# Eight warm-up matmuls, a later first mask, and another order of GpSimd's splits in the head of a graph-attention kernel

## The chip, the cores and the metric

The kernel runs on one core of a Trainium2 chip. The metric is the device time of one execution in microseconds (us); lower is better. Engines are named as in the profile: PE is TensorE's matrix multiply, PEld its weight load, DVE VectorE, ACT ScalarE, POOL GpSimd, SP SyncE, which here only issues DMAs.

## What is computed

```python
output = einsum('bni,io->bno', feature, weight)
q = einsum('bni,io->bno', feature, wq)
k = einsum('bni,io->bno', feature, wk)
alpha = einsum('bno,bmo->bnm', q, k)
alpha = maximum(alpha, 0.0) * (graph != 0)
alpha = softmax(alpha, axis=1)
y = x + einsum('bnm,bmo->bno', alpha, output)
y = (y - mean(y)) / sqrt(var(y) + 1e-5)      # over the last axis
```

There are 128 elements, each with 128 nodes of 512 float32 features, a 128x128 adjacency matrix and three shared 512x512 weights.

## The kernel before

**Number format.** A float32 operand is split into a high part, written by ACT as the rounded type fp32r, and a low part, the difference, made by POOL or DVE (`x_hi`/`x_lo`, `t_hi`/`t_lo`, `s_hi`/`s_lo`, `moving_hi`/`moving_lo`). One product is then three matmuls: high by high, high by low, low by high.

**Work.** The kernel forms M = Wq Wk^T once. Elements come in groups of four, one load `xT` of 1 MB to a group (`xT_raw`, one buffer; only group 1 has its own, `xT_raw1`). Groups form units: unit 0 is group 0, unit 1 is groups 1 and 2, unit 2 is groups 3 and 4, and so on. Unit 0's q = M x is multiplied out directly (`project`). In every later unit q is made by a seven-product scheme of 2x2 blocks: for j = 0 and 1 the products k = 1, 6, 7, 5, 4, 3, 2 (`PRODUCTS`), of blocks of x, of sums of blocks of x (T: `t_sum`, made by POOL's `sum_t`, high by ACT's and low by POOL's `split_t`, two parts to a group) and of blocks or sums of blocks of M (S). DVE adds the products up in `tmp` (`sum_u2`, `sum_u3`, `sum_u4`, `sum_c22`, ...), ACT splits the sums (`split_c`) and POOL makes the low parts, but for the last two of a unit, which DVE makes (`c_lo_late`). Then PE does for each element `left` (values), `right` (values and scores) and `attend`; DVE masks (`make_mask`, once a group; `mask_scores`), finds the maximum, and does residual and statistics; ACT the exponentials and the normalising (`normalise`); POOL one small power for each element (`inverse_deviation`, the tile `rstd`).

**Order.** Each engine has a queue written out by hand, with semaphores between the engines; an engine stops at its first wait. SP's queue is such a queue too. What matters for the head:

- PE: `WARM_UP` matmuls of no use on zeros (L341), then M (L346, L352), `project`, `left(0)`, `right(0)`, which waits for all four low parts of the first q (`q0_lo_done`, L486), the other elements of unit 0, then unit 1's products. k = 1, j = 0 waits for part 0 of `x_lo` of both groups (L392), k = 6 for part 0 of T_lo, k = 5 for part 1 of T_lo, k = 3 for part 1 of `x_lo`; for j = 1, k = 3 waits for `sum_u2(1, 1)` (L420), which waits for `copy_p1(1, 1)` on ACT. `right` of the unit's first element takes the chunks in the order 0, 2, 3, 1: chunk 0 waits for four POOL low parts, chunk 3 for six, chunk 1 for DVE's two (L449 to L453).
- SP: the load of group 3 into `xT_raw` waits until all of group 2 has been read from it:

```python
if g > 2:
    sp.wait_ge(x_hi_done, 2 * g)
    wait_x_lo(sp, g - 1, 1)
    sp.wait_ge(t_sum_done, 4 * (g - 1))
sp.dma_start(xT_raw[:, :, :, :].rearrange("p c e n -> p (c e n)"), xT[g, :, :]).then_inc(xT_loaded, 16)
```

- POOL in unit 0: T_lo of group 1, T sums of group 2, the four `s_lo`, then both parts of `x_lo` of group 2, both of its T_lo with a `rstd` behind each; in unit 1: `rstd`, T sums of group 3 (0 and 1), `rstd`, T sums (2 and 3), six low parts of q.
- ACT in unit 1: `copy_p1(1, 0)`, `normalise` twice, `split_x(3, 0)`, `normalise`, `split_c(1, 0, 22)`, `split_x(3, 1)`, `split_c` 21, `normalise`, `split_c` 12, `copy_p1(1, 1)`, `split_c` 11, and so on.

Of the kernel before, what the change touches and what calls it, by code (L numbers as in the profile page):

```python
# [13 lines left out]
PACK = 4  # L14
HALF = P // 2
EPS = 1e-5
WARM_UP = 6
RING = 7
COLS = 8
SCRATCH = 1024  # L20
# [11 lines left out]
def graph_attention_layernorm(  # L32
# [34 lines left out]
    with ExitStack() as ctx:  # L67
# [438 lines left out]
        def _(act):  # L506
# [78 lines left out]
            for u in range(LAST + 1):  # L585
                here = elements(u)
                if u == 0:
                    split_q0(0)
                    split_x(1, 0)
                    split_x(1, 1)  # L590
                    split_q0(1)
                    split_t(1, 0)
                    split_q0(2)
                    split_t(1, 1)
                    split_s(0)
                    split_s(1)
                    split_q0(3)
                    split_s(2)
                    split_s(3)
                else:  # L600
                    before = elements(u - 1)
                    more = u < LAST
                    copy_p1(u, 0)
                    normalise(before[-4])
                    normalise(before[-3])
                    if more:
                        split_x(2 * u + 1, 0)
                    normalise(before[-2])
                    split_c(u, 0, 22)
                    if more:  # L610
                        split_x(2 * u + 1, 1)
                    split_c(u, 0, 21)
                    normalise(before[-1])
                    split_c(u, 0, 12)
                    copy_p1(u, 1)
                    split_c(u, 0, 11)
                    split_c(u, 1, 22)
                    if more:
                        split_t(2 * u + 1, 0)
                    split_c(u, 1, 21)  # L620
                    split_c(u, 1, 12)
                    split_c(u, 1, 11)
                    if more:
                        split_t(2 * u + 1, 1)
                split_v(here[0])
                exponentials(here[0])
                split_probs(here[0])
                for e, E in enumerate(here[1:], 1):
                    if e >= 4:
                        normalise(here[e - 4])  # L630
                    exponentials(E)
                    split_probs(E)
                    split_v(E)
                    if u == 0 and e == 1:
                        split_x(2, 0)
                        split_x(2, 1)
                    if u == 0 and e > 1:
                        split_t(2, e - 2)
                    if 0 < u < LAST - 1 and 4 <= e < 6:
                        split_x(2 * u + 2, e - 4)  # L640
                    if 0 < u < LAST - 1 and e >= 6:
                        split_t(2 * u + 2, e - 6)
# [4 lines left out]
        def _(pool):  # L647
# [57 lines left out]
            for u in range(LAST + 1):  # L705
                here = elements(u)
                if u == 0:
                    split_t(1, 0)
                    split_t(1, 1)
                    for n in range(4):  # L710
                        sum_t(2, n)
                    for n in range(4):
                        split_s(n)
                    split_x(2, 0)
                    split_x(2, 1)
                    split_t(2, 0)
                    inverse_deviation(here[0])
                    split_t(2, 1)
                    inverse_deviation(here[1])
                    continue  # L720
                before = elements(u - 1)
                more = u < LAST
                g = 2 * u + 1
                inverse_deviation(before[-2])
                if more:
                    sum_t(g, 0)
                    sum_t(g, 1)
                inverse_deviation(before[-1])
                if more:
                    sum_t(g, 2)  # L730
                    sum_t(g, 3)
                for which in BLOCKS:
                    split_c(u, 0, which)
                split_c(u, 1, 22)
                split_c(u, 1, 21)
                if more:

                    pool.wait_ge(c_lo_late, 2 * u)
                    split_x(g, 0)
                    split_x(g, 1)  # L740
                    split_t(g, 0)
                g = 2 * u + 2
                for e, E in enumerate(here):
                    if e == 2 and more:
                        split_t(g - 1, 1)
                    if u < LAST - 1:
                        if e == 3:
                            for n in range(3):
                                sum_t(g, n)
                        if e == 4:  # L750
                            sum_t(g, 3)
                        if e in (4, 5):
                            split_x(g, e - 4)
                        if e in (6, 7):
                            split_t(g, e - 6)
                    if e >= 2:
                        inverse_deviation(here[e - 2])
# [4 lines left out]
        def _(dve):  # L762
# [133 lines left out]
            for u in range(LAST + 1):  # L896
                here = elements(u)
                if u == 0:
                    split_q0(0)
                    dve.wait_ge(m_copied, 2)  # L900
                    sum_s(0, 0, 0, a21, a22, ALU.add)
                    sum_s(1, 1, 1, s_sum[:, 0, :, :], a11, ALU.subtract)
                    sum_s(2, 0, 2, a11, a21, ALU.subtract)
                    sum_s(3, 2, 3, a12, s_sum[:, 1, :, :], ALU.subtract)
                    split_q0(1)
                    make_mask(0)
                    split_q0(2)
                    split_q0(3)
                else:
                    before = elements(u - 1)  # L910
                    residual(before[-2])
                    find_shift(before[-4])
                    find_shift(before[-3])
                    statistics(before[-2])
                    mean_variance(before[-2])
                    add_eps(before[-2])
                    residual(before[-1])
                    statistics(before[-1])
                    sum_u2(u, 0)
                    mean_variance(before[-1])  # L920
                    sum_u3(u, 0)
                    add_eps(before[-1])
                    sum_u4(u, 0)
                    find_shift(before[-2])
                    sum_c22(u, 0)
                    make_mask(UNITS[u][0])
                    sum_c21(u, 0)
                    sum_c12(u, 0)
                    find_shift(before[-1])
                    sum_c11(u, 0)  # L930
                    sum_u2(u, 1)
                    sum_u3(u, 1)
                    sum_u4(u, 1)
                    sum_c22(u, 1)
                    sum_c21(u, 1)
                    sum_c12(u, 1)
                    sum_c11(u, 1)
                    split_c(u, 12)
                    split_c(u, 11)
                mask_scores(here[0])  # L940
                find_max(here[0])
                split_v(here[0])
                invert_sum(here[0])
                mask_scores(here[1])
                find_max(here[1])
                split_probs(here[0])
                invert_sum(here[1])
                if u == 0:
                    split_x(1, 0)
                split_probs(here[1])  # L950
                split_v(here[1])
                if u == 0:
                    split_x(1, 1)
                for e, E in enumerate(here[2:], 2):
                    mask_scores(E)
                    if e >= 4:
                        find_shift(here[e - 4])
                    find_max(E)
                    residual(here[e - 2])
                    invert_sum(E)  # L960
                    statistics(here[e - 2])
                    split_probs(E)
                    mean_variance(here[e - 2])
                    split_v(E)
                    add_eps(here[e - 2])
                    if e == 2 and len(UNITS[u]) == 2:
                        make_mask(UNITS[u][1])
# [41 lines left out]
```

## Time and profile before

| | |
|---|---|
| median of the runs | 878.12 us (877.73 to 879.08) |
| the profiled execution's own time | 879.24 us |
| its span, first to last instruction | 877.4 us |
| PE busy | 864.6 us (99%) |
| POOL busy | 655.7 us (75%) |
| DVE busy | 706.0 us (80%) |
| ACT busy | 497.8 us (57%) |
| PE's waits in the span | 2.1, 1.5, 1.2 and 0.7 us, all in the first 52 us |

Times in rows are from the start of the span. "Busy" counts time inside instructions; matmuls overlap in the records, so consecutive ones start closer together than the duration shown. An idle time and what released it stand in square brackets at the end of a row.

### The profile page before, as it was taken

Reading aid. Unit: us, or ns where it says so; the run is one execution under the profiler, and the core shown is the slowest. Engines: PE = TensorE matmul, PEld = TensorE weight load, DVE = VectorE, ACT = ScalarE, POOL = GpSimd, SP = SyncE. Lnnn points to the kernel's source line nnn. Section 1 sums busy time; section 2 is a strip of 40 time slices with the busy share of each in tenths; the row PEclk is TensorE's granted clock in tenths of the full one; section 3 lists DMA queues with packets and bytes.
Section 4 is the critical chain, followed back from the end, with each engine's and each line's share of the span. In section 5 each row is a group of like instructions: output and inputs, shape, how many; then the busy total and the mean of one; then the engine's idle time right before and its main releaser. Section 6 shows DMA issues by size and latency. Waiting matters only on the chain.

```text
span 877.4 us, 13884 instructions
## 1 busy us (share of the span) xinstructions
PE 864.6 (99%) x4898; PEld 787.3 (90%) x4898; DVE 706.0 (80%) x1590; ACT 497.8 (57%) x948; POOL 655.7 (75%) x481
## 2 busy tenths in 40 slices
PE   9999999999999999999999999999999999999996
PEld 5879989899998989989899998989989899998996
DVE  3898878888787887878888787887878878787775
ACT  4654655646565474655646565474655646566444
POOL 3998687877868788687887868878687887867530
PEclk9999999999999999999999999999999999999999
DMA  8151524526243261523516344261523616344141
GB/s 311 37 184 58 180 87 123 187 68 195 98 134 131 85 217 59 171 93 121 192 64 196 102 124 142 84 210 67 168 97 112 201 58 197 107 118 147 47 135 49
DMA packets 46869, 113.10 MB, mean 129 GB/s; under 512 B 5200, under 2 KB 5200, under 8 KB 42576
## 3 DMA queue, kind: packets, MB, share of 16 engines
q1 hardware_dynamic: 46800, 112.22, 39.2%
q8 instruction: 39, 0.64, 0.3%
q14 instruction: 30, 0.25, 0.1%
HBM read 78.64 MB, written 33.55 MB: 128 GB/s over the span
## 4 chain that ended last, share of the span: by engine, by line
PE 95%; POOL 4%; DMA 0%; DVE 0%; ACT 0%; issue 0%; ACTq 0%; POOLq 0%
PE vs_psum L439 29%; PE vs_psum L455 20%; PE vs_psum L430 19%; PE q_psum L430 14%; PE out_psum L472 3%; PE out_psum L467 3%; PE out_psum L475 3%; POOL t_sum L674 1%; POOL t_lo L679 1%; POOL s_lo L690 1%; POOL x_lo L650 1%; PE out_psum L352 0%; PE q_psum L352 0%; DMA wqk_raw<-wqkT 0%; PE q_psum L346 0%; PE out_psum L470 0%
## 5 line engine op out<-in xcount | busy, mean ns | idle before, releaser
L650 POOL TENSOR_TENSOR x_lo<-xT_raw,x_hi 128x1024 fp32r<-128x1024 f32 x62 | 149.2, 2419 | 100.6 <-ACT x_hi L511 78.9
L555 ACT ACTIVATE x_rows<-x_rows,shift,rstd 128x512 f32<-128x512 f32 x128 | 102.6, 814 | 148.1 <-DVE shift L867 145.7
L439 PE MATMUL vs_psum<-moving_hi,x_hi 128*128 128x384 f32 x512 | 172.0, 336 | 0.0
L439 PE MATMUL vs_psum<-moving_hi,x_lo 128*128 128x384 f32 x512 | 171.7, 335 | 0.0
L439 PE MATMUL vs_psum<-moving_lo,x_hi 128*128 128x384 f32 x512 | 171.7, 335 | 0.0
L679 POOL TENSOR_TENSOR t_lo<-t_sum,t_hi 128x1024 fp32r<-128x1024 f32 x62 | 150.6, 2439 | 14.8 <-ACT t_hi L519 14.8
L455 PE MATMUL vs_psum<-moving_hi,x_hi 128*128 128x256 f32 x512 | 144.0, 281 | 1.5 <-DVE moving_lo L885 1.5
L455 PE MATMUL vs_psum<-moving_hi,x_lo 128*128 128x256 f32 x512 | 144.7, 283 | 0.0
L455 PE MATMUL vs_psum<-moving_lo,x_hi 128*128 128x256 f32 x512 | 144.5, 282 | 0.0
L685 POOL TENSOR_TENSOR moving_lo<-tmp,moving_hi 128x512 fp32r<-128x512 f32 (+1 forms) x96 | 119.2, 1263 | 18.5 <-ACT moving_hi L532 18.5
L696 POOL TENSOR_TENSOR rstd<-var_eps,minus_half 128x1 f32<-128x1 f32 x128 | 73.4, 574 | 78.2 <-DVE var_eps L862 78.2
L532 ACT ACTIVATE moving_hi<-tmp 128x512 fp32r<-128x512 f32 (+1 forms) x128 | 78.0, 611 | 57.0 <-DVE tmp L775 56.7
L775 DVE TENSOR_TENSOR tmp<-q_psum,tmp 128x512 f32<-128x512 f32 (+1 forms) x112 | 74.7, 672 | 43.8 <-ACT tmp L527 21.5
L837 DVE SCALAR_TENSOR_TENSOR probs_lo<-exps,inv_sum,probs_hi 128x128 fp32r<-128x128 f32 x128 | 102.1, 798 | 7.5 <-ACT probs_hi L549 7.5
L455 PEld LDWEIGHTS vs_psum<-moving_hi,x_hi 128*128 128x128 f32 x512 | 97.0, 189 | 5.8 <-DVE moving_lo L885 1.8
L455 PEld LDWEIGHTS vs_psum<-moving_lo,x_hi 128*128 128x128 f32 x512 | 97.1, 190 | 4.4
L455 PEld LDWEIGHTS vs_psum<-moving_hi,x_lo 128*128 128x128 f32 x512 | 97.5, 190 | 0.0
L439 PEld LDWEIGHTS vs_psum<-moving_hi,x_hi 128*128 128x128 f32 x512 | 96.7, 189 | 0.6
L439 PEld LDWEIGHTS vs_psum<-moving_lo,x_hi 128*128 128x128 f32 x512 | 96.6, 189 | 0.6
L538 ACT ACTIVATE v_hi<-vs_psum 128x512 fp32r<-128x512 f32 x128 | 74.8, 584 | 37.9 <-DVE alpha L819 32.8
L439 PEld LDWEIGHTS vs_psum<-moving_hi,x_lo 128*128 128x128 f32 x512 | 96.1, 188 | 0.0
L842 DVE TENSOR_TENSOR v_lo<-vs_psum,v_hi 128x512 fp32r<-128x512 f32 x128 | 86.5, 676 | 9.7 <-ACT v_hi L538 8.8
(119 smaller groups left out, 2039.7 us busy)
## 6 DMA issues: line engine op xcount, KB each, us to landing
xT_raw<-xT SPq DMA_DIRECT2D x32, 1024.0 KB, 5.5
x_rows<-rows SPq DMA_DIRECT2D x128, 256.0 KB, 3.8
y_rows<-x_rows SPq DMA_DIRECT2D x128, 256.0 KB, 2.8
adj<-adjT SPq DMA_DIRECT2D x32, 256.0 KB, 4.6
wqk_raw<-wqkT SPq DMA_DIRECT2D x4, 512.0 KB, 5.1
w_raw<-w SPq DMA_DIRECT2D x1, 1024.0 KB, 10.0
```

The costliest lines, as they stand in the source:

```text
L430: mm = nc.tensor.matmul(to, weight(tiles, k, jj, j), operand(x, t, u, k, jj), start=(n == 0), stop=(n == 5))
L439: mm = nc.tensor.matmul(vs_psum[:, E % 2, V0:V0 + LEFT], data[:, slot, i, E % PACK, :], mov[:, i, 0:3, :], start=(n == 0), stop=(n == 3 * ...
L455: mm = nc.tensor.matmul(vs_psum[:, E % 2, V0 + LEFT:S0 + P], data[:, slot, i, E % PACK, :], mov[:, i, 3:q + 1:q - 3, :], start=(n == 0), s ...
L532: nc.scalar.activation(q_out(moving_hi, u, chunk, h), c, ACT.Copy).then_inc(c_hi_done, 1)
L538: nc.scalar.activation(v_hi[:, E % 2, :], vs_psum[:, E % 2, V0:V0 + D], ACT.Copy).then_inc(v_hi_done, 1)
L555: nc.scalar.activation(x_rows[:, E % RING, :], x_rows[:, E % RING, :], ACT.Identity, bias=shift[:, c:c + 1], scale=rstd[:, c:c + 1]).then_ ...
L650: nc.gpsimd.tensor_tensor(x_lo[:, g % 3, 2 * part:2 * part + 2, :, :], xT_raw[:, 2 * part:2 * part + 2, :, :], f32(x_hi[:, g % 3, 2 * part ...
L679: nc.gpsimd.tensor_tensor(t_part(t_lo, u, g, 2 * part), t_sum[:, 2 * part:2 * part + 2, :, :], f32(t_part(t_hi, u, g, 2 * part)), ALU.subt ...
L685: nc.gpsimd.tensor_tensor(q_out(moving_lo, u, chunk, h), c, f32(q_out(moving_hi, u, chunk, h)), ALU.subtract).then_inc(c_lo_done, 1)
L775: return nc.vector.tensor_tensor(tmp[:, j, to, 0:n], bank(j, k, n), tmp[:, j, term, 0:n], ALU.add)
L837: nc.vector.scalar_tensor_tensor(probs_lo[:, E % 2, :], exps[:, E % 2, :], inv_sum[:, c:c + 1], f32(probs_hi[:, E % 2, :]), ALU.mult, ALU. ...
L842: nc.vector.tensor_tensor(v_lo[:, E % 2, :], vs_psum[:, E % 2, V0:V0 + D], f32(v_hi[:, E % 2, :]), ALU.subtract).then_inc(v_lo_done, 1)
```

## The change

Two more warm-up matmuls; ACT makes both T_hi parts of group 2 right behind both x_hi parts, in place of one behind element 2 and one behind element 3; POOL makes part 1 of `x_lo` of group 2 last in unit 0, in place of second of the group's four splits; DVE makes the first mask behind the first q's low parts 2 and 3, in place of ahead of them.

```diff
-WARM_UP = 6
+WARM_UP = 8
...
                     if u == 0 and e == 1:
                         split_x(2, 0)
                         split_x(2, 1)
-                    if u == 0 and e > 1:
-                        split_t(2, e - 2)
+                        split_t(2, 0)
+                        split_t(2, 1)
...
                     split_x(2, 0)
-                    split_x(2, 1)
                     split_t(2, 0)
                     inverse_deviation(here[0])
                     split_t(2, 1)
                     inverse_deviation(here[1])
+                    split_x(2, 1)
                     continue
...
                     split_q0(1)
-                    make_mask(0)
                     split_q0(2)
                     split_q0(3)
+                    make_mask(0)
```

## Rows read from the trace of the kernel before

**Rows 1.** The page: the chain that ended last, by engine; normalising on ACT.

```profile
PE 95%; POOL 4%; DMA 0%; DVE 0%; ACT 0%; issue 0%; ACTq 0%; POOLq 0%
...
L555 ACT ACTIVATE x_rows<-x_rows,shift,rstd 128x512 f32<-128x512 f32 x128 | 102.6, 814 | 148.1 <-DVE shift L867 145.7
```

**Rows 2.** PE's longest wait: us in total, times, longest.

```profile
PE vs_psum L430 <- POOL t_lo L679: 2.1, 1, 2.1
```

**Rows 3.** Timeline of PE in the head: start, us, engine, line, operation.

```profile
1.19 2.74 PE L342 MATMUL vs_psum<-warm 128*128 128x512 bf16 x6 [1.19 <-DVE warm L870]
4.65 3.78 PE L346 MATMUL q_psum<-wqk_raw 128*128 128x512 f32 x4 [0.72 <-DMA wqk_raw<-wqkT]
...
32.07 0.34 PE L439 MATMUL vs_psum<-moving_hi,x_lo 128*128 128x384 f32 x1
33.91 0.39 PE L455 MATMUL vs_psum<-moving_hi,x_hi 128*128 128x256 f32 x1 [1.50 <-DVE moving_lo L885]
...
51.98 0.47 PE L430 MATMUL vs_psum<-t_hi,s_hi 128*128 128x512 f32 x1 [2.11 <-POOL t_lo L679]
```

**Rows 4.** Timeline of DVE around the first mask.

```profile
30.15 2.50 DVE L765 TENSOR_SCALAR adj<-adj 128x512 f32<-128x512 int32 x1
32.58 1.28 DVE L885 TENSOR_TENSOR moving_lo<-vs_psum,moving_hi 128x512 fp32r<-128x512 f32 x2
```

**Rows 5.** Timeline of ACT: the exponential of element 2.

```profile
45.40 0.40 ACT L543 ACTIVATE exps<-alpha,neg_max 128x128 f32<-128x128 f32 x1 [3.44 <-DVE neg_max L826]
```

**Rows 6.** Timeline of POOL from x_lo of group 2 to T sums of group 3.

```profile
43.72 3.39 POOL L650 TENSOR_TENSOR x_lo<-xT_raw,x_hi 128x1024 fp32r<-128x1024 f32 x1
...
47.07 2.46 POOL L650 TENSOR_TENSOR x_lo<-xT_raw,x_hi 128x1024 fp32r<-128x1024 f32 x1
...
49.49 2.35 POOL L679 TENSOR_TENSOR t_lo<-t_sum,t_hi 128x1024 fp32r<-128x1024 f32 x1
51.80 0.59 POOL L696 TENSOR_TENSOR rstd<-var_eps,minus_half 128x1 f32<-128x1 f32 x1
52.37 2.40 POOL L679 TENSOR_TENSOR t_lo<-t_sum,t_hi 128x1024 fp32r<-128x1024 f32 x1
...
57.09 1.30 POOL L674 TENSOR_TENSOR t_sum<-xT_raw 128x512 f32<-128x512 f32 x1
...
59.72 0.54 POOL L696 TENSOR_TENSOR rstd<-var_eps,minus_half 128x1 f32<-128x1 f32 x1
```

**Rows 7.** Group 3's load; us to landing of the loads issued at 49.59, 77.64, 100.32.

```profile
49.59 0.33 SPq L280 DMA_DIRECT2D xT_raw<-xT  x1
...
xT_raw<-xT SPq DMA_DIRECT2D x1, 1024.0 KB, 4.7
...
xT_raw<-xT SPq DMA_DIRECT2D x1, 1024.0 KB, 5.7
...
xT_raw<-xT SPq DMA_DIRECT2D x1, 1024.0 KB, 6.8
```

**Rows 8.** Timelines of POOL, ACT, DVE and PE in unit 1, up to its first element.

```profile
62.93 5.07 POOL L685 TENSOR_TENSOR moving_lo<-tmp,moving_hi 128x512 fp32r<-128x512 f32 x4
...
70.08 1.29 POOL L685 TENSOR_TENSOR moving_lo<-tmp,moving_hi 128x512 fp32r<-128x512 f32 x1 [0.17 <-ACT moving_hi L532]
...
64.35 0.58 ACT L527 ACTIVATE tmp<-vs_psum 128x512 f32<-128x512 f32 x1
...
65.03 1.49 DVE L775 TENSOR_TENSOR tmp<-q_psum,tmp 128x512 f32<-128x512 f32 x2 [1.35 <-ACT tmp L527]
...
71.27 1.48 DVE L812 TENSOR_TENSOR moving_lo<-tmp,moving_hi 128x512 fp32r<-128x512 f32 x2
...
67.74 0.39 PE L430 MATMUL q_psum<-x_hi,s_hi 128*128 128x512 f32 x1
...
73.28 0.28 PE L455 MATMUL vs_psum<-moving_hi,x_hi 128*128 128x256 f32 x1
...
73.64 0.28 PE L455 MATMUL vs_psum<-moving_hi,x_hi 128*128 128x256 f32 x1
```

## The prediction

> **What bounds the kernel.** I read the page's chain of waits first: PE holds 95% of it and POOL nearly all the rest [rows 1]. The list of waits on PE then shows where PE stops at all: the longest is 2.1 us for POOL's T_lo in unit 1's product k = 6 [rows 2]. PE's timeline gives the places [rows 3]: 1.50 us ahead of `right(0)`, 2.11 us ahead of k = 6, and nothing longer than the start-up. Behind 52 us PE never waits, so the span moves by as much as PE's work in unit 1 moves, and the question is only when PE is through `right` of unit 1's first element. Two timelines bound that place: POOL's in the head, without a gap up to 52.37 [rows 6], and the stretch from 57 to 74 us, where POOL, ACT and DVE make q's blocks with little to spare [rows 8].
>
> **Term 1, the warm-up.** Six matmuls take 2.74 us from 1.19, some 0.43 us each, which is 512 columns at TensorE's lower level of 1.2 GHz; the first useful matmul waits 0.72 us for its weights and starts at 4.65 [rows 3]. Two more bring the records' end to 1.19 + 2.74 + 2 x 0.43 = 4.79, so M starts 0.14 late at worst. At best it saves what is slow in the first useful matmuls: four take 3.78 as recorded, the ends included; a tenth or two. I take 0, bounds -0.2 and +0.14.
>
> **Term 2, the mask.** It takes 2.50 us on DVE, from 30.15, and the last two low parts of the first q are behind it, from 32.58, 1.28 us for both [rows 4]. Put behind them, it lets them end by about 31.7, when ACT has made the last high part. PE has its last matmul of `left(0)` issued at 32.07 + 0.17 = 32.24 [rows 3], so `right(0)` starts there, not at 33.91: 1.67 us earlier. The mask itself is then done by about 32.7 to 34, as its user, `mask_scores(0)`, comes up at 34. Taken alone this is worth nothing: PE would wait at k = 6 so much the longer, as POOL is what is late there. Two DVE splits of `x_lo` of group 1 move ahead with it, and so does what they cost POOL (one of POOL's own lengthens to 3.39 where its twin takes 2.46 [rows 6]); I take that cost as the same, and POOL's first split of group 2 as ending at 47.1 as before.
>
> **Term 3, POOL's order.** ACT's two T_hi now sit ahead of element 2's exponential, which waited 3.44 us for DVE anyway [rows 5]; at 2.1 us for two they are hidden there. POOL: x_lo part 0 ends at 47.1, T_lo part 0 at 49.4 in place of 51.84; k = 6 starts at 49.56 in place of 51.98 [rows 3, 6]. That is 2.42 us gained. Then `rstd` 0.55 and T_lo part 1, to 52.35 (k = 5 comes at 53.1: no wait), `rstd` 0.55, and x_lo part 1 from 52.9 to 55.3. k = 3, j = 0, would come at 55.8: no wait, with 0.5 us to spare. Were that all, the kernel would take 2.4 us less.
>
> **Term 4, what is now late.** x_lo part 1 is the last reader of `xT_raw`, and SP's queue holds group 3's load until it is done. Before, it was done at 49.5 and the load was issued at 49.59 [rows 7]; now it is issued at 55.34, 5.75 us later. Behind it on SP stand an adjacency load and the stores of elements 0 and 1 with the row loads after them; the first store went out at 55.66, so these hardly shift. The load took 4.7 us here, 5.7 and 6.8 in the next two [rows 7]. I take the middle of the first two, 5.2, as nothing else is in flight ahead of it: it lands at 60.55, where before it landed at 54.3, 2.8 us ahead of its use. So POOL starts the T sums of group 3 at 60.6 and not at 57.09 [rows 6], 3.5 us later, and ACT stops at `split_x(3, 0)` with `normalise`, the `split_c` of unit 1 and `copy_p1(1, 1)` behind it.
>
> The Trainium skill, "DMA: Bandwidth & Descriptors", section "Anatomy of one DMA — SWDGE (gpsimd) path", gives 2.0 us plus the bytes at 436 GB/s; as an estimate that is 4.4 us for this load, and the sum below would end 0.8 us lower by it. No row here shows one as fast; the sum goes by the rows.
>
> **PE's first new wait.** POOL gets to the `rstd` of element 3 at 60.6 + 2.63 (59.72 - 57.09 [rows 6]) = 63.2 and at once goes on to the next T sum, 63.75 to 65.05. DVE's shift of element 3 reads two tiles of SBUF, and such steps of DVE end only when POOL's running one does (I read so from POOL's 3.39 beside DVE [rows 6] and from the mask's 2.50 [rows 4]): 65.1. ACT then has a `normalise` of 0.81 [rows 1], a split of 0.6 and the copy of 0.58 [rows 8], done at about 66.95; `sum_u2(1, 1)` ends 0.8 later. k = 3, j = 1 starts at 67.8, where it did at 67.74 [rows 8]. The 2.42 us are gone here.
>
> **PE's second new wait.** POOL took 68.0 - 57.09 = 10.9 us from the first T sum to the fourth low part [rows 6, 8]; now 60.6 + 10.8 = 71.4. Then come the fifth and sixth, 1.27 each: 73.95. DVE's two late ones, 0.7 each [rows 8], are ready to start from 72 on and share their port with POOL, one by one: port time from 71.4 is 2 x 1.27 + 2 x 0.65 = 3.85, so the last is done at 75.25. Chunk 1 of `right` started at 73.64 [rows 8]. PE is there 1.6 us later than before, and nothing behind it gives that back.
>
> The Trainium skill, "SBUF — State Buffer", section "SBUF: two separate sides", says that the pair of ports shared by VectorE and GpSimd is an exclusive lock for a whole instruction; POOL's 3.39 against 2.46 agrees. With no such lock chunk 1 would follow chunk 3 and the sum would be +0.7.
>
> **Sum.** 0 (warm-up) - 2.42 (k = 6) + 2.52 (k = 3, j = 1) + 1.5 (the low parts) = +1.6 us. Against the profiled execution, 879.24 (span 877.4 and 1.8 around it), that is 880.8; the profiled one lies 1.1 over the median, so for the median 878.12 + 1.6 = 879.7. What a measurement of this kernel can tell from no change is about 0.2%, 1.76 us.
>
> **Bounds of the unknown ones.** Load 4.7 to 5.7 us: +1.1 to +2.1. Lock or not: down to +0.7. Warm-up -0.2 to +0.14. Own range of this case: 878.8 to 881.0.
>
> **The rivals.**
>
> *The gain stays (faster).* The 2.42 us survive if group 3's load is hidden as before. It takes POOL's first T sum of group 3 starting by 57.5 or so; for: POOL waits for nothing between 43.72 and 52.37. Against: the load can't be issued before 55.3 and no load took under 4.6. It would want POOL's head some 2 us earlier than I have it, for instance by fewer blocks from DVE. 875.7 us. Chance 0.10.
>
> *The two cancel.* The load takes 4.7 or less, and the low parts of DVE fit between POOL's: +0.7 - 0.5 = about +0.2, 878.3 us. For: the load at 49.59 took 4.7. Chance 0.16.
>
> *A slow load.* It shares the engines with stores and row loads and takes 6.8, as the third did [rows 7]: 1.6 us more than I took, all of it on POOL's chain: +3.2, 881.3 us. For: stores are due at the same time. Chance 0.14.
>
> *The change does nothing for T_lo.* If ACT's T_hi came late, POOL would stop ahead of T_lo; but ACT is idle there [rows 5]. I hold it under 0.01 and leave it in the first case.
>
> **How the numbers follow.** My own case has 0.60. Its centre lies just under 1.76, so some 0.25 of it is over that bound and 0.35 under. Slower 0.25 + 0.14 = 0.39; within 0.2% 0.35 + 0.16 = 0.51; faster 0.10. The range from 877.3 to 881.6 leaves out the gain and the ends of the others, under 2 in 10.
>
> **What would show it.** Right: no wait at `right(0)`; k = 6 starts near 49.6 and its T_lo ends at 49.4; SP issues group 3's load at 55.3; the first T sum of group 3 starts at 60.6, released by the DMA; PE waits some 2.5 us at k = 3, j = 1 for DVE's sum, and one or two times at `right` of element 4. Wrong: a first T sum before 59, or PE through unit 1 without a wait; or k = 6 late for another reason, such as x_lo part 0 ending well off 47.1.

## The result: 0.17% slower, and two misses of opposite sign

The changed kernel takes 879.57 us in the median of 22 runs (879.01 to 880.88), the kernel before 878.72 (876.44 to 879.57, 22 runs) beside it; the ratio is 1.0017, 95% interval 1.0012 to 1.0023, which is +1.5 us; the two medians differ by 0.85 us and the two profiled executions by 0.2. The forecast was +1.6 us, too little to tell from no change. The measured difference is as small, though its interval leaves out 1. The total came out in part by luck: one of its terms, the warm-up, was wrong by 2.4 us in the profiled execution (1.6 in the medians that bear on it), and the rest by about 1 us the other way. Of 30 later runs of the kernel before, 4 lie between 876.55 and 877.28 and 26 between 877.77 and 879.21, so a median mixes two times, and profiles are compared below with a profile of the same kind.

The page of the changed kernel, its span and its chain of waits:

```profile
span 877.5 us, 13888 instructions
...
PE 91%; POOL 5%; DMA 2%; DVE 1%; ACT 1%; issue 0%; SPq 0%; ACTq 0%; POOLq 0%; DVEq 0%
```

The list of PE's waits (us in total, times, longest):

```profile
PE q_psum L430 <- DVE tmp L776: 2.8, 1, 2.8
PE vs_psum L342 <- DVE warm L871: 1.2, 1, 1.2
PE vs_psum L430 <- POOL x_lo L650: 0.9, 1, 0.9
PE vs_psum L430 <- POOL t_lo L679: 0.7, 1, 0.7
```

The waits of before for T_lo [rows 2] and for the first q's low parts [rows 3] have become 0.7 and nothing; in their place stand 2.8 us for DVE's sum (its line is 776 now) and 0.9 for x_lo part 0 at k = 1, which the forecast did not have. A transfer holds 2% of the chain that ended last, where it was 0% [rows 1]. But for the wait at k = 1, that is the mechanism that was forecast. What was not forecast is in the timeline of PE. Before, two lines that [rows 3] leave out:

```profile
8.23 2.99 PE L346 MATMUL out_psum<-wqk_raw 128*128 128x512 f32 x4
10.65 0.79 PE L352 MATMUL q_psum<-wqk_hi 128*128 128x512 f32 x1
```

In the changed kernel:

```profile
1.19 3.60 PE L342 MATMUL vs_psum<-warm 128*128 128x512 bf16 x8 [1.19 <-DVE warm L871]
4.60 2.45 PE L346 MATMUL q_psum<-wqk_raw 128*128 128x512 f32 x4
6.88 1.88 PE L346 MATMUL out_psum<-wqk_raw 128*128 128x512 f32 x4
8.20 0.80 PE L352 MATMUL q_psum<-wqk_hi 128*128 128x512 f32 x1
...
47.23 0.48 PE L430 MATMUL vs_psum<-t_hi,s_hi 128*128 128x512 f32 x1 [0.72 <-POOL t_lo L679]
...
65.91 0.50 PE L430 MATMUL q_psum<-x_hi,s_hi 128*128 128x512 f32 x1 [2.77 <-DVE tmp L776]
66.24 0.39 PE L430 MATMUL q_psum<-x_lo,s_hi 128*128 128x512 f32 x1
...
67.72 0.63 PE L430 MATMUL q_psum<-x_hi,m_hi 128*128 128x512 f32 x1
68.15 0.63 PE L430 MATMUL q_psum<-x_lo,m_hi 128*128 128x512 f32 x1
```

M's first four matmuls took 3.78 us before [rows 3]; now the first four take 2.45 and the next four 1.88. At TensorE's upper level, 2.4 GHz, these float32 matmuls start 0.43 us apart, at the lower, 1.2 GHz, 0.85 apart; fp32r matmuls of 512 columns start 0.23 and 0.43 us apart, and the bf16 warm-ups 0.43. Before, the first six start 0.85 us apart or more; in the changed kernel only the first two are slower than 0.43. M's next part, L352, starts at 8.20 and not 10.65: the whole head is 2.4 us earlier for it. And behind the wait of 2.77 us the level falls: from 66.9 to 70.3 matmuls of 512 columns are 0.43 apart and not 0.23. In a table by stretch (busy time of PE, PEld, DVE, ACT, POOL, then the granted clock, the DMA share and GB/s) of the changed kernel:

```profile
65.90:66.90 1.00, 0.99 (x4) 0.86 (x5) 0.94 (x2) 0.00 (x0) 1.00 (x2) 1.00 0.59 184
66.90:70.20 3.30, 3.30 (x9) 2.58 (x8) 2.14 (x4) 2.32 (x4) 3.30 (x3) 0.52 0.01 4
```

The timeline of POOL:

```profile
17.12 1.30 POOL L674 TENSOR_TENSOR t_sum<-xT_raw 128x512 f32<-128x512 f32 x1
...
42.31 2.43 POOL L650 TENSOR_TENSOR x_lo<-xT_raw,x_hi 128x1024 fp32r<-128x1024 f32 x1
44.71 2.37 POOL L679 TENSOR_TENSOR t_lo<-t_sum,t_hi 128x1024 fp32r<-128x1024 f32 x1
...
50.50 2.39 POOL L650 TENSOR_TENSOR x_lo<-xT_raw,x_hi 128x1024 fp32r<-128x1024 f32 x1
...
58.76 1.29 POOL L674 TENSOR_TENSOR t_sum<-xT_raw 128x512 f32<-128x512 f32 x1 [4.21 <-DMA xT_raw<-xT]
...
64.38 7.50 POOL L685 TENSOR_TENSOR moving_lo<-tmp,moving_hi 128x512 fp32r<-128x512 f32 x6
```

SP's queue, and the load's row with the us to its landing:

```profile
52.95 0.33 SPq L280 DMA_DIRECT2D xT_raw<-xT  x1
```

```profile
xT_raw<-xT SPq DMA_DIRECT2D x1, 1024.0 KB, 5.7
```

Shift them by the 2.4 us of the head and they answer to [rows 6, 7] as forecast: the first T sum of group 3 starts 1.7 us later than before in spite of the earlier head, released by the DMA. POOL then runs without a gap: six low parts in 7.50 us, where before the fifth (at 68.61, 0.62 us) and the sixth [rows 8] waited for ACT. Last the timeline of DVE: the mask behind the low parts of the first q [rows 4], the sum on which PE waits, and the two late low parts [rows 8]:

```profile
27.71 1.50 DVE L886 TENSOR_TENSOR moving_lo<-vs_psum,moving_hi 128x512 fp32r<-128x512 f32 x2
29.13 1.07 DVE L766 TENSOR_SCALAR adj<-adj 128x512 f32<-128x512 int32 x1
...
65.16 1.49 DVE L776 TENSOR_TENSOR tmp<-q_psum,tmp 128x512 f32<-128x512 f32 x2 [1.35 <-ACT tmp L527]
...
71.13 1.90 DVE L813 TENSOR_TENSOR moving_lo<-tmp,moving_hi 128x512 fp32r<-128x512 f32 x2
```

### The profile page after: what moved, and what is told of

Same layout as the page of the kernel before. It is cut to its first block, busy times and chain, and to the rows that moved or that the text cites. A ratio compares the mean times of both kernels' runs of the same rounds, so it can differ in the third digit from the quotient of the medians.

```text
span 877.5 us, 13888 instructions
## 1 busy us (share of the span) xinstructions
PE 864.6 (99%) x4900; PEld 787.6 (90%) x4900; DVE 707.3 (81%) x1590; ACT 497.9 (57%) x948; POOL 655.4 (75%) x481
## 4 chain that ended last, share of the span: by engine, by line
PE 91%; POOL 5%; DMA 2%; DVE 1%; ACT 1%; issue 0%; SPq 0%; ACTq 0%; POOLq 0%; DVEq 0%
PE vs_psum L439 29%; PE vs_psum L455 20%; PE vs_psum L430 18%; PE q_psum L430 14%; PE out_psum L472 3%; PE out_psum L467 3%; PE out_psum L475 3%; DMA xT_raw<-xT 2%; POOL t_sum L674 2%; POOL t_lo L679 1%; POOL x_lo L650 1%; POOL s_lo L690 1%; PE out_psum L470 0%; POOL rstd L696 0%; SPq L302 0%
```

## The experiments

"M fast" or "M slow" below means that M's first float32 matmuls start 0.43 or 0.85 us apart. "Unit 2 starts" below is PE's first product of unit 2; behind it PE does not wait until the tail, so it stands for the end. It is at 103.46 in the profile of before and at 103.68 in that of the changed kernel.

**One: the warm-up alone.** The kernel before with

```diff
-WARM_UP = 6
+WARM_UP = 8
```

> The kernel before with eight warm-up matmuls and nothing else. Theory A (the warm-up is worth what the first useful matmuls lose at TensorE's lower level): the eight matmuls that form the first part of M start 0.43 us apart and not 0.85, the first T sum of group 1 starts near 17.1 us and not 19.57, product k = 6 of unit 1 near 49.5, and as nothing behind it waits, the time falls by about 2.4 us, ratio 0.997. Theory B (the warm-up is worth nothing that lasts, as I predicted): within 0.2 us of before, ratio 1.000. If the runs of before differ among themselves in where the level rises, the medians differ by less than the two profiles do.

Measured: 878.13 us (876.56 to 878.87, 11 runs), ratio 0.9990 (0.9981 to 0.9999). The profiled execution took 876.63 us; M is fast in it, and all of the head is 2.6 us earlier, as is unit 2, which starts at 100.84. The first T sum of group 1 starts at 16.98. Its timeline of PE:

```profile
4.79 1.98 PE L346 MATMUL q_psum<-wqk_raw 128*128 128x512 f32 x4
...
49.40 0.47 PE L430 MATMUL vs_psum<-t_hi,s_hi 128*128 128x512 f32 x1 [2.12 <-POOL t_lo L679]
```

Theory A holds for what the level is worth. The median moved by only 0.6 us, since 4 of the 11 runs are at 876.6 to 876.8 and 7 at 878.0 to 878.9. Each run also lists its mean granted clock over the whole execution: 0.998 in the four, 0.996 in the seven.

**Two: everything but the warm-up.** The changed kernel with `WARM_UP = 6`.

> The changed kernel with six warm-up matmuls, so the mask and the order of ACT and POOL alone. Theory A (two effects of opposite sign cancel in the change): product k = 6 starts near 49.6 us, group 3's load is issued at 55.4 and lands at 61, k = 3, j = 1 starts at 68.2 and the time is 2 to 3 us over that of before, ratio 1.003. Theory B (the warm-up gives nothing): the same as the changed kernel, ratio 1.0017.

Measured: 881.19 us (879.52 to 882.06, 8 runs), ratio 1.003 (1.002 to 1.004). The orders of the three engines cost 2.4 us in the medians (8 runs, spread over 2.5 us), and the two warm-ups take 1.6 of that back (881.19 against 879.57). In the profile M is slow, the first T sum of group 1 starts at 18.92 and unit 2 at 105.49; in the changed kernel both are 1.8 us earlier. The load is issued at 54.74 and lands after 5.8 us, and PE waits 2.8 us for DVE's sum. Two effects of opposite sign make up the change.

**Three: x_lo part 1 back in second place.** All else as changed:

```diff
                     split_x(2, 0)
+                    split_x(2, 1)
                     split_t(2, 0)
                     inverse_deviation(here[0])
                     split_t(2, 1)
                     inverse_deviation(here[1])
-                    split_x(2, 1)
```

> The changed kernel with POOL's x_lo part 1 of group 2 put back to second place, all else as changed (eight warm-ups, later mask, ACT's early T_hi). Theory A (the late load is what the change loses by): the load of group 3 is issued at 47.2 us and lands at about 52.5, k = 6 starts at 49.5, PE never waits behind it, and the time is 2.4 us under before, 3.3 us under the changed kernel; ratio 0.997. Theory B (something else in the new order, ACT's queue or the mask, costs the time): it stays at 1.000 or above.

Measured: 878.48 us (878.10 to 879.85, 11 runs), ratio 1.0002 (0.9993 to 1.001). That is 1.1 us under the changed kernel, not 3.3: neither theory alone. The load is early (47.07) and the T sums of group 3 start at 54.51, but PE, early by the later mask, now waits 3.1 us for T_lo, and the level falls behind that wait:

```profile
49.51 0.77 PE L430 MATMUL vs_psum<-t_hi,s_hi 128*128 128x512 f32 x1 [3.09 <-POOL t_lo L679]
50.07 0.63 PE L430 MATMUL vs_psum<-t_lo,s_hi 128*128 128x512 f32 x1
```

Unit 2 starts at 102.48, 1.64 later than in experiment one, whose k = 6 started 0.11 earlier.

**Four: x_lo part 1 in third place.** POOL makes x_lo 0, T_lo 0, rstd, x_lo 1, T_lo 1, rstd:

```diff
                     inverse_deviation(here[0])
+                    split_x(2, 1)
                     split_t(2, 1)
                     inverse_deviation(here[1])
-                    split_x(2, 1)
```

> The changed kernel with POOL's x_lo part 1 of group 2 in third place: x_lo 0, T_lo 0, rstd, x_lo 1, T_lo 1, rstd. Theory A (load early enough, T_lo part 0 early too): k = 6 starts at 47.2 us, k = 5 waits for T_lo part 1 until 52.5 (some 1.8 us), the load is issued at 50.0 and lands at 55 to 56, so the T sums of group 3 start at 55.6, PE does not wait again and unit 1 ends 3.0 us earlier than before: 875.7 us, ratio 0.9966. Theory B (the stretch of unit 1 behind the load is tight at any load over 50): it ends level with the variant with x_lo second, 2.4 us under before.

Measured: 877.66 us (876.65 to 877.95, 11 runs), ratio 0.9989 (0.9981 to 0.9998). The profiled one has unit 2 at 100.90, so 2.6 us under before, about as theory B has it, though `left` of element 4 starts at 67.16, 0.7 us ahead of experiment one. Most of the 0.7 goes at that element's `attend`. DVE, PE and POOL of this variant there, one after the other:

```profile
73.31 1.95 DVE L838 SCALAR_TENSOR_TENSOR probs_lo<-exps,inv_sum,probs_hi 128x128 fp32r<-128x128 f32 x1
```

```profile
75.32 0.50 PE L472 MATMUL out_psum<-v_hi,probs_lo 128*128 128x512 f32 x1 [0.39 <-DVE probs_lo L838]
```

```profile
70.35 4.76 POOL L650 TENSOR_TENSOR x_lo<-xT_raw,x_hi 128x1024 fp32r<-128x1024 f32 x2 [1.23 <-DVE moving_lo L813]
...
75.06 4.87 POOL L679 TENSOR_TENSOR t_lo<-t_sum,t_hi 128x1024 fp32r<-128x1024 f32 x2
```

DVE's step, which takes 0.34 where POOL leaves the port alone (at 80.03 in the same timeline), takes 1.95, ending where POOL's x_lo of group 3 does. The Trainium skill, "SBUF — State Buffer", section "SBUF: two separate sides", calls the ports that the two share an exclusive lock; this row agrees.

**Five: the changed kernel with the wait filled.** Ahead of k = 3, j = 1 of unit 1, 12 matmuls into a free bank, results unused:

```diff
                     else:
+                        if u == 1:
+                            pe.wait_ge(h_done, elements(0)[2] + 1)
+                            for n in range(12):
+                                nc.tensor.matmul(out_psum[:, 0, :], m_hi[:, 0, 0:P], m_hi[:, 0, :],
+                                                 start=True, stop=True)
                         pe.wait_ge(u2_done, nth(u, 1))
```

> The changed kernel with 12 matmuls of no use (512 columns each, into a free bank) ahead of product k = 3, j = 1 of unit 1, where PE waits 2.77 us. Theory A (the level falls because of that wait): the product starts at 65.9 us as before the fillers, its and the next product's matmuls are 0.23 us apart and not 0.43, left of element 4 starts at 68.7 and not 70.28; right's chunk 3 then waits for the sixth low part at 71.9 and chunk 1 for DVE's second at 73.05, so of 1.65 us only 0.6 reach the end: 879.0 us, ratio 1.0010 to before. Theory B (the level falls whatever PE does there): no difference to the changed kernel, 879.6.

Measured: 879.84 us (879.26 to 880.31, 12 runs), ratio 1.0020 (1.0012 to 1.0028). The level stays up, which is theory A's mechanism, and nothing is gained, which is theory B's time. The waits in its timeline of PE (lines 5 higher):

```profile
66.09 0.50 PE L435 MATMUL q_psum<-x_hi,s_hi 128*128 128x512 f32 x1 [0.33 <-DVE tmp L781]
...
72.63 0.39 PE L460 MATMUL vs_psum<-moving_hi,x_hi 128*128 128x256 f32 x1 [0.72 <-POOL moving_lo L690]
...
73.19 0.39 PE L460 MATMUL vs_psum<-moving_hi,x_hi 128*128 128x256 f32 x1
...
78.16 0.50 PE L477 MATMUL out_psum<-v_hi,probs_lo 128*128 128x512 f32 x1 [0.37 <-DVE probs_lo L843]
```

With the level up, `right` of element 4 waits 0.72 us for the sixth low part, its chunk 1 starts 0.1 us late behind DVE's two, and its `attend` waits for probs_lo: the limits that the fall of the level had hidden. Unit 2 starts at 103.75, against 103.68. The changed kernel's own runs agree: five of the 22 have a mean granted clock of 0.997 or 0.998, so little or no fall, and take 879.7 to 880.3 us; the 17 at 0.994 to 0.996 take 879.0 to 880.9.

**Six: the late load alone.** The kernel before, six warm-ups, one wait more on SP, which holds the load of group 3 until element 1's rstd is done:

```diff
                     sp.wait_ge(t_sum_done, 4 * (g - 1))
+                if g == 3:
+                    sp.wait_ge(rstd_done, 2)
```

> The kernel before, with one more wait on SP: the load of group 3 goes out only when the rstd of element 1 is done, at 55.3 us and not at 49.59. Nothing else is changed. Theory A (the late load alone makes PE wait in unit 1): the load lands at 60.5 to 61, the T sums of group 3 start there, u2 of j = 1 ends at 67.7 to 68.3, PE waits some 0.3 us there and again at right of element 4, where chunk 1 follows at 75.2: 1.5 to 2 us over before, ratio 1.002. Theory B (the load has slack): within 0.3 us of before.

Measured: 880.25 us (878.83 to 881.84, 12 runs), ratio 1.0022 (1.0012 to 1.0033). Its runs lie at 878.8 to 879.7 (six) and 880.8 to 881.8 (six). Its profiled execution, one of the first six, has a fast M with six warm-ups (first T sum at 16.86), so it compares with experiment one: load issued at 52.69, landed after 5.5, T sums of group 3 at 58.28, waits of 0.24 us at k = 3, j = 1, 0.68 at `right` of element 4 and 0.38 at its `attend`, unit 2 at 103.11. That is 2.27 us over experiment one, from the load alone; the medians give 1.6.

**Seven: the mask alone.** The kernel before with

```diff
                     split_q0(1)
-                    make_mask(0)
                     split_q0(2)
                     split_q0(3)
+                    make_mask(0)
```

> The kernel before with only the first mask moved behind the first q's low parts. Theory A (POOL's T_lo bounds k = 6): right of element 0 starts at 32.24 us and not 33.91, PE waits 2.1 + 1.6 = 3.7 us at k = 6 in place of 2.11, k = 6 starts at 51.98 as before, ratio 1.0000. Theory B (PE's 1.67 us reach the end): 876.5 us, ratio 0.998.

Measured: 878.92 us (876.69 to 881.89, 12 runs), ratio 1.0013 (0.9999 to 1.0026); a difference of the times isn't shown. In the profile M is fast again with six warm-ups, PE waits 0.9 us at k = 1 and 3.09 at k = 6, and the granted clock is 0.50 from 49 to 52 us; unit 2 starts at 102.29, 1.45 later than in experiment one. Four of the twelve runs are at 881.65 to 881.89, above any run of before, with a mean clock of 0.994; why they take that long stays open. One is at 876.69 with 0.998, so the level does not fall in every execution.

**Eight: eight warm-ups and k = 6's wait filled.** Experiment one with nine idle matmuls:

```diff
                     if j == 0:
+                        if u == 1:
+                            pe.wait_ge(h_done, elements(0)[1] + 1)
+                            for n in range(9):
+                                nc.tensor.matmul(out_psum[:, 1, :], m_hi[:, 0, 0:P], m_hi[:, 0, :],
+                                                 start=True, stop=True)
                         pe.wait_ge(s_lo_done, 4)
```

> The kernel with eight warm-ups alone, and 9 matmuls of no use ahead of product k = 6 of unit 1, where PE waits 2.1 us for T_lo. Its 11 runs lay in two clusters, 876.6 and 878.0 to 878.9. Theory A (the upper cluster are executions in which the level of TensorE fell behind that wait, which costs 1.5 us): all runs lie near 876.6, median 876.7, ratio 0.9976, and k = 6 starts at 49.4 with its matmuls 0.23 us apart. Theory B (the upper cluster are executions in which M ran at the lower level in spite of eight warm-ups): the two clusters stay, median 878.

Measured: 876.76 us (876.44 to 877.59, 12 runs) beside 878.21 for before (876.41 to 879.20, 23 runs); ratio 0.9992 (0.9983 to 1.0), so against before it is not clear of noise. But the upper group of experiment one's runs is gone: 11 of 12 runs are under 877.2. The mean clock is 0.997 to 0.999 in all twelve. This is theory A, and the lowest median of all.

**Nine: x_lo in third place and k = 5's wait filled.** Experiment four with seven such matmuls ahead of k = 5.

> The variant with x_lo part 1 in third place, and 7 matmuls of no use ahead of product k = 5, where PE waits 1.6 us for T_lo part 1. Theory A (a fall of the level behind that wait makes its runs at 877.6 to 877.95): the runs close up at 876.7 to 877.2, median 876.9, ratio 0.998. Theory B: no change, 877.7.

Measured: 877.36 us (876.71 to 877.88, 11 runs), ratio 0.9993 (0.9985 to 1.0002). The runs did not close up; the spread of experiment four has another cause, which stays open.

**Ten: the kernel before, profiled again.**

> The kernel before, unchanged, profiled once more. Its runs lay at 876.6 and at 878.2 to 879.3. If this execution is at 876.6, M's first matmuls are 0.43 us apart and the first T sum starts near 17.0, with six warm-ups; if near 878.2, either M is fast and the level falls behind the wait at k = 6, or M is slow; at 879.2 M is slow, as in the first profile.

Measured: 878.92 us, M slow with six warm-ups (four matmuls in 3.78 us), as in the first profile:

```profile
4.66 3.78 PE L346 MATMUL q_psum<-wqk_raw 128*128 128x512 f32 x4 [0.73 <-DMA wqk_raw<-wqkT]
8.23 2.69 PE L346 MATMUL out_psum<-wqk_raw 128*128 128x512 f32 x4
10.36 0.79 PE L352 MATMUL q_psum<-wqk_hi 128*128 128x512 f32 x1
```

**Eleven: experiment one, profiled again.**

> The kernel before with eight warm-ups, profiled once more. Theory A: M is fast again (0.43 us apart), and if the time is about 878.2 the level stands at 0.5 for some 3 us behind the wait at k = 6. Theory B: at 878.2 M is slow, 0.85 us apart.

Measured: 876.41 us, M fast, k = 6 at 49.14, no fall behind its wait of 2.12. Neither profile of this kernel fell into its upper group of runs. What happens there is inferred from two things: experiment eight removed it, and its seven runs have a mean clock of 0.996 for the 0.998 of the others. Some 3 us at half the clock, as experiment three has them in 876 us, make 0.0017 (an estimate), and that profile has 0.996 too. That speaks for a fall of the level; that it comes behind k = 6's wait rests on experiment eight alone.

**Twelve: eight warm-ups, later mask, k = 6's wait filled with 13.** Experiment eight with the mask of experiment seven.

> The kernel before with eight warm-ups, the later mask, and 13 matmuls of no use ahead of product k = 6 of unit 1, where PE then waits 3.1 us. Theory A (the later mask is worth nothing of itself and costs only by the longer wait, behind which the level falls): right of element 0 starts some 1.5 us earlier than without the move, k = 6 starts at 49.4, the level stays up, the runs lie at 876.4 to 877.6 as with the 9 fillers and the early mask, median 876.8. Theory B (the later mask delays something else, DVE or POOL, by itself): median 878 or more even so.

Measured: 876.91 us (876.63 to 877.30, 11 runs) beside 878.13 (876.30 to 879.32, 15 runs), ratio 0.9992 (0.9982 to 1.0001); k = 6 at 49.69, level up, unit 2 at 101.12. With the level held, the later mask costs no more than 0.2 us; what it costs otherwise is the longer wait.

## Why the prediction came out, step by step

The total was near, and of its terms the first was wrong in kind and the others in size.

**Term 1, the warm-up: wrong, and large.** I took 0, with -0.2 as the best case, since "four take 3.78 as recorded, the ends included; a tenth or two". The 3.78 were the lower level itself: of the next four of the same kind, which I had not compared by spacing, two more started 0.85 us apart and only the last were faster, and in the changed kernel eight need what four did (8.20 - 4.60 against 8.23 - 4.65). The view by stretch shows a granted clock of 1.00 in these microseconds in both kernels, even over warm-ups 0.43 us apart; only the spacing tells the level there. Measured, a fast M is worth 1.8 to 2.6 us of head, by how late the level rose in the slow one, and all of it reaches unit 2: 2.6 between before and experiment one, 2.5 between ten and eleven, 1.8 between two and the changed kernel. Whether M is fast varies from one execution to the next: with eight warm-ups it was in all nine profiles, with six in two of five (experiments six and seven, not before, two and ten). The Trainium skill, "TensorE: Matmul & The Clock Gate", section "What's actually happening", says that the same kernel can have more or fewer slow matmuls from run to run; these five agree.

**Term 2, the mask: right in its place, wrong in its price.** `right(0)` starts without a wait, and the time goes to the next wait, as forecast. But a longer wait is not free: behind 3.1 us of it the level fell in both profiles that had it, and unit 2 came some 1.5 us later (experiments three and seven); with the wait filled it costs nothing (twelve). In the changed kernel k = 6 comes early, and this price isn't paid.

**Term 3, POOL's order: right.** k = 6 starts at 47.23 against 49.40 in experiment one, 2.17 us earlier, where I had 2.42. PE also waits 0.9 us for x_lo part 0 ahead of k = 1, which I had not; it costs nothing, as k = 6 waits behind it in any case.

**Term 4 and the first new wait: right in mechanism.** The load is issued 5.9 us later than in experiment one (5.75 forecast) and took 5.7 us, not 5.2. k = 3, j = 1 starts 0.8 us later than in experiment one (65.91 against 65.12), where I had 0.1. The whole miss is in the start of group 3's first T sum, 4.3 us later than in experiment one and not 3.5: 0.5 of it is the load's own time, 0.2 its issue. The 4.4 us that the prediction quotes beside its 5.2 would have been farther off. Why this load took 5.7 us stays open.

**The second new wait: the term was there and hidden.** The low parts were to cost 1.5 us more, with one or two waits at `right` of element 4. The changed kernel has none there. Experiment five shows them: chunk 1 of `right` at 73.19 against 71.01 in experiment one, 2.2 in all, 1.2 of it behind k = 3. In the changed kernel itself the fall of the level took their place, from 66.9 to 70.3, at nearly the same price, so that lifting it gained nothing. Unforeseen by either was a third limit, element 4's probs_lo, held by POOL's x_lo of group 3, an idle time of 0.4 us on PE in experiments five and six, 0.5 as counted by the starts of its matmuls.

**The sum.** Forecast: 0 for the warm-up, +1.6 for the rest. Measured in profiles with a fast M: +2.84 for the rest (unit 2 at 103.68 against 100.84; 0.8 of it at k = 3, j = 1 and 2.05 behind). The load alone makes 2.27 when nothing else is changed; the warm-up makes -2.6 between the profile of before and experiment one. In timed medians the rest is +2.4 (experiment two) and the warm-up -1.6 on top of it. My rivals of a surviving gain and of a cancelling one are ruled out by experiments two and six; that of a slow load had its direction right, but the load took 5.7 us, not 6.8. The forecast of 879.7 for the median was so near 879.57 because a warm-up taken as nothing and orders taken as too cheap made up for each other, and because the kernel before was at 878.72 and not at the 878.12 that the forecast started from. In the prediction's working 10.9 was taken as 10.8, 65.1 and the three steps behind it make 67.1 and not 66.95, and the bounds named add up to 880.4 at the top, not 881.0; none of these decides anything.

## What to carry to other kernels

A reader's order that frees a shared buffer is part of the transfer's path: whoever moves the last reader moves the load, and here that cost more than the earlier products gave. Read the level of TensorE from the spacing of equal matmuls in every stretch: the clock column showed the fall at 66.9 us, but not the low level at the start. And where a wait on it grows, count the level's fall behind it. When two limits lie on one another, removing the visible one shows nothing; a filler or an early operand tells which is underneath.

## What the runs showed of the hardware

- Six or eight matmuls ahead of the first useful one decide over 1.8 to 2.6 us, and six do it in some executions only. Eight also close the idle 0.72 us ahead of M; no run separates their number from that. This accounts for most of the spread of the kernel before, 876.3 to 879.6: of its 97 runs beside the experiments 95 have a mean granted clock of 0.997 or 0.998, so the late ones have no fall in the record. Experiment eight spreads over 1.2 us.
- Behind waits of 2.77 us and more on TensorE the level was at 1.2 GHz for some 3 us in all four profiles that had one (changed kernel, two, three, seven); in the changed kernel four matmuls went at the upper level first. Behind waits of 2.1 us it stayed up in each profile that had one. The seven runs of experiment one at 0.996 make it likely that it falls behind 2.1 us too in some executions; no profile shows that. Of the runs of before, which has the same wait, only two in 97 have such a clock (877.75 and 877.77 us), and why eight warm-ups bring it more often stays open.
- A DVE step that reads `exps` and `probs_hi` ended when POOL's running one did: 1.95 us for 0.34 (experiment four).
